# A graph network with two expert layers: degree sums moved from the first dispatch into the first expert chunks, and expert rows stored in node order

**Profile.** One profiled execution on the slowest core, in us unless ns is written; L12 is line 12 of the kernel. 1 busy time (PEld: TensorE's weight loads), 2 busy tenths in 40 slices (PEclk: granted clock), 3 DMA queues, 4 the chain that ended last, 5 costly groups with the idle time before them and its releaser, 6 DMA issues. The chain is left out here.

```text
span 4649.2 us, 76917 instructions
## 1 busy us (share of the span) xinstructions
PE 3304.4 (71%) x18703; PEld 2534.2 (55%) x18704; DVE 2340.2 (50%) x5426; ACT 851.8 (18%) x2471; POOL 2424.5 (52%) x2307
## 2 busy tenths in 40 slices
PE   5487887878788847169970466666666699926999
PEld 4254554545454746159970244444444489925998
DVE  7677878778883669123334344444444361121222
ACT  0122333223331300023320000000000034402332
POOL 0277777777775559750017577777777500022111
PEclk9688999889899855589995677777777799967999
DMA  2655556664442650322226433333333431163111
GB/s 92 217 152 155 156 151 169 172 175 129 131 126 67 160 182 0 124 75 70 70 86 220 135 105 106 106 106 105 106 106 106 87 119 48 46 227 116 54 54 45
DMA packets 524342, 541.38 MB, mean 116 GB/s; under 512 B 188297, under 2 KB 438202, under 8 KB 523386
## 3 DMA queue, kind: packets, MB, share of 16 engines
q0 software_dynamic: 104784, 270.32, 20.2%
q1 hardware_dynamic: 254144, 146.49, 11.9%
q10 hardware_dynamic: 165226, 122.43, 8.8%
HBM read 407.47 MB, written 131.48 MB: 116 GB/s over the span
## 5 line engine op out<-in xcount | busy, mean ns | idle before, releaser
L1589 POOL DMA_INDIRECT e_rows<-xn,e_rec x832 | 920.4, 1106 | 444.2 <-issue 228.8
L1670 PE MATMUL e_pa<-e_rows,e_pick 128*128 x1928 | 712.1, 527 | 575.1 <-DVE e_pick L1614 555.1
L1589 POOL DMA_INDIRECT e_rows<-y,e_rec x868 | 822.5, 948 | 310.9 <-issue 226.0
L1670 PEld LDWEIGHTS e_pa<-e_rows,e_pick 128*128 128x128 f32 x1928 | 464.3, 260 | 822.5 <-issue 749.7
L1670 PE MATMUL e_pa<-e_msg,e_pick 128*128 128x256 f32 x1856 | 581.1, 440 | 217.7 <-DVE e_msg L1610 216.3
L1670 PEld LDWEIGHTS e_pa<-e_msg,e_pick 128*128 128x128 f32 x1856 | 345.5, 207 | 427.2 <-DVE e_msg L1610 259.9
L1614 DVE TENSOR_SCALAR e_pick<-node_ids,e_rec 128x128 f32 x964 | 294.9, 369 | 472.3 <-SPq L1545 241.0
L2217 PE MATMUL x_po<-w,x_ht 128*128 x1744 | 402.9, 379 | 0.0
L1362 ACT ACTIVATE so_pick_lo<-iota,so_minus_lo 128x128 bf16<-128x128 f32 x832 | 249.8, 387 | 623.7 <-PE so_py L1377 436.8
L1659 PE MATMUL e_pe<-w_edge,e_attr 64*128 64x256 f32 x1856 | 353.8, 461 | 2.1 <-DVE so_moved L913 2.1
L2217 PEld LDWEIGHTS x_po<-w,x_ht 128*128 128x128 f32 x1744 | 319.1, 190 | 36.8
(11 more groups left out here) (296 smaller groups left out, 4729.6 us busy)
## 6 DMA issues: line engine op xcount, KB each, us to landing
e_attr<-in_attr_pairs ACTq DMA_DIRECT2D x464, 64.0 KB
xs<-zeros ACTq DMA_DIRECT2D x28, 516.0 KB
x_x<-xs SPq DMA_DIRECT2D x56, 258.0 KB, 2.7
e_rows<-y,e_rec POOLq DMA_INDIRECT x868, 2.8
xs<-zeros ACTq DMA_DIRECT2D x53, 256.0 KB
x_x<-xs SPq DMA_DIRECT2D x106, 128.0 KB
ys<-x_y ACTq DMA_DIRECT2D x106, 128.0 KB
so_ids<-ids_src ACTq DMA_DIRECT2D x64, 208.0 KB
```

Source lines behind the costliest of these rows:

```text
L1589: pool.indirect_dma_start(out=rows[:, u, k], out_offset=None, in_=table, in_offset=bass.IndirectOffsetOnAxis(ap=rb[:, u, k, row_word:row_w ...
L1670: last = nc.tensor.matmul(pa[u % 2][:, 0:D], pick[:, u % 2, k], moving, start=k == 0, stop=k == PAIR - 1)
```

**Starting point.**

| | us |
|---|---|
| median of 3 runs | 4648.41 (4645.75 to 4648.86) |
| the profiled execution | 4651.1 |
| span of its trace | 4649.2 |
| TensorE busy | 3304.4 (71%) |
| GpSimd busy | 2424.5 (52%) |
| VectorE busy | 2340.2 (50%) |
| ScalarE busy | 851.8 (18%) |

**Computes.**

```python
edge_index = jnp.stack([src, dst])                 # 6250 nodes, 106250 edges, 256 features
x = x + L0_gnn(layernorm(x), edge_index, edge_attr_64, ...)
x = x + L0_ffn(layernorm(x), ...)                  # 8 experts, hidden 512, every node goes to its top 2
x = x + L1_gnn(layernorm(x), edge_index, edge_weight, ...)
x = x + L1_ffn(layernorm(x), ...)                  # 8 experts, hidden 1024, top 1

def L0_ffn(x, Wg, bg, W1, b1, W2, b2):
    _, idx = top_k(x @ Wg + bg, 2)
    mask = one_hot(idx, 8).sum(axis=-2)
    h = gelu(einsum('td,edh->teh', x, W1) + b1)
    y = einsum('teh,ehd->ted', h, W2) + b2
    return einsum('ted,te->td', y, mask)

def L1_gnn(h, edge_index, w, W, b, W1, b1, W2, b2):
    # rows and columns of edge_index, and a self loop of weight 1 for every node
    deg = segment_sum(w, row)
    dinv = where(deg > 0, rsqrt(deg), 0)
    msgs = (h @ W)[col] * (dinv[row] * w * dinv[col])
    h7 = segment_sum(msgs, row) + b
    return relu(h7 @ W1 + b1) @ W2 + b2
```

**Modification.** Three things. The edge columns are padded from 832 to 848, 8 for each of the 106 expert chunks, and `Degrees` becomes a set of calls that `experts` makes: VectorE makes the one-hots of slot s at the end of its stage s, TensorE multiplies slot s-1 at the end of its stage s, and the roots and the store of `dinv` follow behind the last chunk. The dispatch now takes a separate source for each of the two choices, writes the row's address in node order behind its 256 words (rows of 260 words, loaded twice), and the experts store each chunk's rows with an indirect scatter by GpSimd to that address. The merge "m0" then reads two plain tensors in node order on SyncE's queue, and the last scatter parts run beside it and no longer beside the experts.

```diff
+DEG_STEP = -(-COLS // CHUNKS0)
+DEG_COLS = CHUNKS0 * DEG_STEP
...
+    def vector_slot(self, dve, g, u):
+
+        nc, pairs_of = self.c.nc, BUCKETS // TWICE
+        if not (static(g) and g < 2):
+            dve.wait_ge(self.multiplied, g - 1)
+        j = bass.ds(g * DEG_STEP, DEG_STEP)
+        nc.vector.tensor_tensor(self.tile[:, u].rearrange("p c (t i) -> p c t i", i=TWICE),
+                                self.tile_of[:].rearrange("p (t i) -> p t i", i=TWICE).unsqueeze(1).broadcast_to([P, DEG_STEP, pairs_of, TWICE]),
+                                self.src_tile[:, j].unsqueeze(2).broadcast_to([P, DEG_STEP, pairs_of, TWICE]), ALU.is_equal).then_inc(self.made, 1)
+        nc.vector.tensor_tensor(self.node[:, u], self.node_of[:], self.src_node[:, j].unsqueeze(1).broadcast_to([P, P, DEG_STEP]), ALU.is_equal)
+        dve.wait_ge(self.made, g + 2)
+        many = [P, DEG_STEP, 3, pairs_of, TWICE]
+        nc.vector.tensor_tensor(self.weighted[:, u].rearrange("p c f (t i) -> p c f t i", i=TWICE),
+                                self.tile[:, u].rearrange("p c (t i) -> p c t i", i=TWICE).unsqueeze(2).broadcast_to(many),
+                                self.weights[:, j].unsqueeze(3).broadcast_to(many), ALU.mult).then_inc(self.weighted_done, 1)
+
+    def tensor_slot(self, pe, g, u):
+
+        nc = self.c.nc
+        pe.wait_ge(self.weighted_done, g + 1)
+        for j in range(DEG_STEP):
+            last = nc.tensor.matmul(self.pd[:, 0:3 * BUCKETS], self.node[:, u, :, j], self.weighted[:, u, j].rearrange("p f t -> p (f t)"),
+                                    start=static(g) and g == 0 and j == 0, stop=False, skip_group_check=True)
+        last.then_inc(self.multiplied, 1)
...
 def experts(...)
@@ tensor
                     last.then_inc(down, 1)
+                if degrees is not None and runs(s - 1):
+                    degrees.tensor_slot(pe, s - 1, 1 - u)
             stages(pe, body)
+            if degrees is not None:
+                degrees.tensor_finish(pe)
@@ vector
                     nc.vector.tensor_scalar(rows_at[:, bass.ds(s, 1)], code, slots[:, bass.ds(s, 1)], None, ALU.max).then_inc(noted, 1)
+                if degrees is not None and runs(s):
+                    degrees.vector_slot(dve, s, u)
+            if degrees is not None:
+                degrees.vector_start(dve)
             stages(dve, body)
+            if degrees is not None:
+                degrees.vector_finish(dve)
...
 def program(...)
-        xs = [c.dram("xs0", [CHUNKS0 * P, D], FP32), c.dram("xs1", [CHUNKS1 * P, WHOLE], FP32)]
-        ys = [c.dram("ys0", [CHUNKS0 * P, D], FP32)]
+        xs = [c.dram("xs0", [CHUNKS0 * P, ADDRESSED], FP32), c.dram("xs1", [CHUNKS1 * P, WHOLE], FP32)]
+        ys = [c.dram("ys0", [CHUNKS0 * P + TOP0 * NODES_PAD, D], FP32)]
...
-            with ExitStack() as ctx_d:
-                degrees = Degrees(c, ctx_d, deg, dinv, dinv_row, ident, iota)
-
-                def while_dispatching(block):
-                    fetch.finish(block)
-                    degrees.beside(block)
-                dispatch(c, "d0", rows["xn1"], place0, TOP0, xs[0], beside=while_dispatching)
-            experts(c, "x0", xs[0], ys[0], CHUNKS0, expert, ident, HID0, w1, None, w2, b2,
-                    beside=lambda b: scatter.part(b, "x0", SORTS))
+            degrees = Degrees(c, ctx_f, deg, dinv, dinv_row, ident, iota)
+            dispatch(c, "d0", rows["xn1"], place0, TOP0, xs[0], beside=fetch.finish, rows_id=rows_id)
+            experts(c, "x0", xs[0], ys[0], CHUNKS0, expert, ident, HID0, w1, None, w2, b2, slots=slots, degrees=degrees)
...
-            rows_pass(c, "m0", rows["x1"], ys[0], place0, TOP0, x_out=rows["x2"], norm=(eps, dinv, rows["y2"], None, None, agg))
+            in_order = [ys[0][CHUNKS0 * P + k * NODES_PAD:CHUNKS0 * P + (k + 1) * NODES_PAD, :] for k in range(TOP0)]
+            rows_pass(c, "m0", rows["x1"], in_order, None, TOP0, x_out=rows["x2"], norm=(eps, dinv, rows["y2"], None, None, agg), in_order=True,
+                      beside=lambda b: scatter.part(b, "m0", SORTS))
```

More of the change, by code:

```diff
@@ L51 @@
 TWICE = 2
-DEG_TILE, DEG_NODE, DEG_WEIGHT, DEG_LEN = 0, 2 * COLS, 3 * COLS, 9 * COLS
 PIECES = 6
@@ L74 @@
 CHUNKS1 = -(-((NODES_PAD * TOP1 + EXPERTS * (P - 1)) // P) // 2) * 2
+DEG_STEP = -(-COLS // CHUNKS0)
+DEG_COLS = CHUNKS0 * DEG_STEP
+DEG_TILE, DEG_NODE, DEG_WEIGHT, DEG_LEN = 0, 2 * DEG_COLS, 3 * DEG_COLS, 9 * DEG_COLS
 REC0 = 2
@@ L989, in _ @@
             deg, pieces = self.deg, self.pieces
-            nc.scalar.activation(deg[:, DEG_TILE:DEG_NODE].rearrange("p (c i) -> p c i", i=TWICE),
+            act.wait_ge(set_up, 1)
+            nc.scalar.activation(deg[:, DEG_TILE:DEG_TILE + 2 * COLS].rearrange("p (c i) -> p c i", i=TWICE),
                                  self.tiles[1].unsqueeze(2).broadcast_to([P, COLS, TWICE]), ACT.Copy)
-            nc.scalar.activation(deg[:, DEG_NODE:DEG_WEIGHT], pieces[:, :, SRC_NODE], ACT.Copy)
-            nc.scalar.activation(deg[:, DEG_WEIGHT:].rearrange("p (c f i) -> p c f i", f=3, i=TWICE),
+            nc.scalar.activation(deg[:, DEG_NODE:DEG_NODE + COLS], pieces[:, :, SRC_NODE], ACT.Copy)
+            nc.scalar.activation(deg[:, DEG_WEIGHT:DEG_WEIGHT + 6 * COLS].rearrange("p (c f i) -> p c f i", f=3, i=TWICE),
                                  pieces[:, :, WEIGHT:WEIGHT + 3].unsqueeze(3).broadcast_to([P, COLS, 3, TWICE]), ACT.Copy).then_inc(doubled, 1)
@@ L1002, in _ @@
             nc.vector.memset(self.one[:], 1.0)
+            for first, n in ((DEG_TILE, 2), (DEG_NODE, 1), (DEG_WEIGHT, 6)):
+                nc.vector.memset(self.deg[:, first + n * COLS:first + n * DEG_COLS], 0.0)
             nc.vector.memset(hit, 0.0).then_inc(set_up, 1)
@@ L1843, in __init__ @@
         self.tile_of = c.sb(ctx, "dg_tile_of", [P, BUCKETS], BF16)
[L1844 to L1847, removed]
+        self.node_of = c.sb(ctx, "dg_node_of", [P, P, DEG_STEP], BF16)
+        self.node = c.sb(ctx, "dg_node", [P, 2, P, DEG_STEP], BF16)
+        self.tile = c.sb(ctx, "dg_tile", [P, 2, DEG_STEP, BUCKETS], BF16)
+        self.weighted = c.sb(ctx, "dg_weighted", [P, 2, DEG_STEP, 3, BUCKETS], BF16)
         self.deg = c.sb(ctx, "dg_deg", [P, 4, TILES], FP32)
@@ L1854, in __init__ @@
         self.pt = c.ps(ctx, "dg_pt", [P, 512])
-    def beside(self, block):
-        nc = self.c.nc
[L1859 to L1930, removed]
@@ new lines, in start @@
+    def start(self):
+        c = self.c
+        self.made = c.sem("dg_made")
+        self.weighted_done = c.sem("dg_weighted")
+        self.multiplied = c.sem("dg_multiplied")
+        self.small = c.sem("dg_small")
+        self.root = c.sem("dg_root")
+        self.stored = c.sem("dg_stored")
+        self.src_tile = self.inputs[:, DEG_TILE:DEG_NODE].rearrange("p (c i) -> p c i", i=TWICE)
+        self.src_node = self.inputs[:, DEG_NODE:DEG_WEIGHT]
+        self.weights = self.inputs[:, DEG_WEIGHT:].rearrange("p (c f i) -> p c f i", f=3, i=TWICE)
@@ new lines, in vector_start @@
+    def vector_start(self, dve):
+        nc = self.c.nc
+        nc.vector.tensor_copy(self.node_of[:], self.iota[:, 0:P].unsqueeze(2).broadcast_to([P, P, DEG_STEP]))
+        nc.vector.tensor_copy(self.tile_of[:], self.iota[:, 0:BUCKETS]).then_inc(self.made, 1)
+        dve.wait_ge(self.made, 1)
+    def vector_slot(self, dve, g, u):
[12 more added lines that the diff above has]
+                                self.weights[:, j].unsqueeze(3).broadcast_to(many), ALU.mult).then_inc(self.weighted_done, 1)
@@ new lines, in tensor_slot, with vector_finish, then @@
+    def tensor_slot(self, pe, g, u):
[5 more added lines that the diff above has]
+        last.then_inc(self.multiplied, 1)
+    def vector_finish(self, dve):
+        nc, N, small = self.c.nc, DEG_COLS // DEG_STEP, self.small
+        n = [0]
+        def then(ins):
+            n[0] += 1
+            ins.then_inc(small, 1)
+            dve.wait_ge(small, n[0])
+        dve.wait_ge(self.multiplied, N)
+        then(nc.vector.tensor_scalar(self.deg[:, 0], self.pd[:, 0:TILES], 1.0, None, ALU.add))
+        then(nc.vector.tensor_tensor(self.deg[:, 1], self.deg[:, 0], self.pd[:, BUCKETS:BUCKETS + TILES], ALU.add))
+        then(nc.vector.tensor_tensor(self.deg[:, 2], self.deg[:, 1], self.pd[:, 2 * BUCKETS:2 * BUCKETS + TILES], ALU.add))
+        nc.vector.tensor_scalar(self.pos[:], self.deg[:, 2], 0.0, None, ALU.is_gt)
+        then(nc.vector.tensor_scalar(self.deg[:, 3], self.deg[:, 2], 1e-30, None, ALU.max))
+        dve.wait_ge(self.root, 1)
+        then(nc.vector.reciprocal(self.inv[:], self.sd[:]))
+        then(nc.vector.tensor_tensor(self.dinv[:], self.inv[:], self.pos[:], ALU.mult))
+        dve.wait_ge(self.multiplied, N + 1)
+        then(nc.vector.tensor_copy(self.by_tile[:], self.pt[0:TILES, 0:P]))
@@ new lines, in scalar_finish, with tensor_finish @@
+    def scalar_finish(self, act):
+        act.wait_ge(self.small, 4)
```

(18 more changed lines are left out.)

**Outcome.** Faster: a run takes 2.8% less time than it did.

The changed kernel took 4520.2 us (median of 4 runs, 4518.1 to 4520.38), the kernel before 4648.64 us beside it (4645.75 to 4653.34). The ratio is 0.9722 with a 95% interval of 0.9705 to 0.9739: 128 us less. The forecast was 4596 us with a range of 4550 to 4645.

What follows compares the result with a forecast made beforehand. The dispatch was taken as held by VectorE's one-hots, the expert chunks then as bound by VectorE: -137 dispatch, +100 experts, +5 tail, -20 merge make -52 us, so 4596 us, range 4550 to 4645.

Steps and rivals of the forecast that it cites:

- the cost in the experts: Expert chunks: the degree work moved there adds 0.95 us per chunk, +100 us, and 5 us for the degrees' tail.
- the gain in the merge: First merge: node order frees GpSimd from 98 gathers, but bytes are the same and DMA already moved 227 GB/s; 20 us saved.
- The dispatch: First dispatch: without the degrees' one-hots beside it, its 98 scatters need 116 us instead of 237.9 + 42.9; 137 us saved.
- The allowance that the prediction took off: First dispatch: twice the loading and a start to pay reduce the saving from 165 us to 137.
- 1.18 us for a scatter: First dispatch: pace of unhindered scatters, from 34 GpSimd instructions in 40 us; 98 scatters then need 116 us.
- VectorE may be the tighter one: Expert chunks: VectorE needs 4.4 to 4.9 us per chunk with the one-hots, where TensorE needs 4.3.
- 5 us of tail: End of the experts: the degrees' tail adds 5 us.
- the 0.56: Expert chunks: TensorE's 8 added degree products at about 0.07 us each make 0.56 us per chunk, 59 us over 106.
- the 1.4 to 1.6: Expert chunks: VectorE's one-hots for 8 columns take 1.4 to 1.6 us per chunk.
- the idle ahead of each weight copy: Expert chunks: VectorE's 0.5 to 1.0 us of idle there was counted in its 4.4 to 4.9 us per chunk.
- The strongest way to be slower: Experts: one-hots hold up GpSimd's indirect stores, 5.7 us per chunk, +209 us, kernel about 4705 us; slower at all 0.11.

**Why the prediction was wrong.**

The direction was right and the size was not: 52 us were forecast, 128 came. The main cause of the outcome is the stall of the first dispatch, 141.8 us, in which VectorE's one-hots for the degree sums kept GpSimd's scatters back and which the change took away. The merge gave 61.5 us more, and the degrees and the new store cost 68.4 us in the experts. Two terms carry the miss: the cost in the experts was put 36.6 us too high, and the gain in the merge 41.5 us too low.

**The dispatch: right.** The prediction said that VectorE's one-hots kept GpSimd's scatters back and counted 137 us saved; the dispatch fell from 294.7 to 152.9 us, 141.8. With the degrees alone moved, and rows, sources and merge as before, the dispatch fell to 151.5 us and the kernel from 4652.29 to 4572.27 us, so it was not the new rows. The allowance that the prediction took off, 28 of 165 us for twice the loading and a start, came out about right by luck: loading the rows twice cost no more than 1.4 us (152.9 against 151.5), while 1.18 us for a scatter was too little. Two of the 34 instructions in 40 us were copies of addresses, and the scatters came every 0.96 + 0.30 = 1.26 us, 124 us for 98 instead of 116. What in the one-hots does it was shown by two kernels that keep the degrees beside the dispatch and differ only in where three FP32 tiles lie: with them in PSUM no scatter took over 1.01 us beside a VectorE that was fully busy; with them in SBUF, so that each operation reads two inputs there, one scatter lasted 318.2 us. In the kernel before one lasted 144.8 us and ended 0.86 us behind the last one-hot.

**The experts: the wrong bound.** The step that failed is that VectorE would set the pace of a chunk ("VectorE may be the tighter one"), with 0.95 us more per chunk and 5 us of tail, 105 us in all; 68.4 came. VectorE ends each chunk with the addition of a bias. From the first bias of the stage to the last a chunk takes (2333.49 - 1886.9) / 105 = 4.253 us after and (2415.10 - 2025.2) / 105 = 3.713 before: +0.54 us, close to the 0.56 that the prediction had worked out for TensorE's 8 added products at full clock (the granted clock is 1.00 there) and then put aside. With the degrees alone moved a chunk took 4.252 us, with the store and the merge alone 3.712: the whole step is that of the degrees, and the new store adds nothing to a chunk.

The one-hots took 1.66 us a chunk (2101.21 to 2102.87 in one), near the 1.4 to 1.6 that were forecast (from a set for 16 columns every 2.86 us; by the starts in the timeline it was 2.94), and VectorE, busy for 72 us of 100, still waited for TensorE's product for 1.00 us a chunk on the mean. What was counted too much is the rest. The sizes that the prediction names for VectorE, 1.4 to 1.6 us of one-hots, 1.45 of copies and sums and 0.5 to 1.0 of idle, come to 3.35 to 4.05 us, less than the 4.3 for TensorE; what lifts them to 4.4 to 4.9 is the address step and register loads, which have no size there, and the address step took 0.20 us. And the idle ahead of each weight copy was added to the new work as if it were work: it shrank from 80.1 to 20.7 us over the stage.

106 x 0.54 = 57 us are the products; most of the other 11 us lie at the end of the stage. There GpSimd's last indirect store started at 2335.35 us, took 0.98, and the merge's first load was issued only at 2347.50, 11.2 us later, where before it was issued 2.8 us behind the last bias (2415.10 + 0.42 to 2418.3). With the store and merge alone, and the degrees not in the experts, the stage grew by 11.2 us as well.

**The merge: mis-sized.** The prediction said that the bytes are the same and that the DMA already moved 227 GB/s at a share of 0.7, so 20 us; 61.5 came. The share was read as a ceiling. The trace before said otherwise: the 98 gathers took 1.10 us each on the mean (0.95 at the median), with 0.30 us between, their idle time was put down to "issue" and to the copy of addresses and none of it to the DMA, so GpSimd set the pace at 107.6 + 33.5 = 141 us. With plain loads from SyncE's queue the DMA moved 356 GB/s, and the stage took 99.0 us, with VectorE busy 30.16 us of 40 in its middle. With the store and the plain merge alone it took 101.3 us. Whether the order of the rows in DRAM has a part in it beside the plain loads was not tried.

**The strongest way to be slower: did not come.** It had VectorE's one-hots hold up GpSimd's new store in every chunk, to 5.7 us per chunk. They do hold GpSimd up, but by little: its copy of 128 addresses took 0.59 us on the mean beside the one-hots, and 0.19 in the same stage with the store and the merge alone; the store's issue took 1.18 us on the mean, and 1.14 there without any one-hots. The period was 4.25 us: each chunk leaves VectorE idle for a while, in which GpSimd can get through, and nothing waits for a store for two chunks.

**What to carry to other kernels.**

Look for one GpSimd DMA instruction that lasts as long as a run of VectorE work beside it: there the two don't overlap, whatever the phase was arranged for, and VectorE's work is better spread over a stage that leaves it gaps. An operand in PSUM freed the scatters too, but not for free: as tried here, with FP32 tiles, the one-hots took 1.56 us for 4 columns where they had taken 2.94 for 16, and the kernel was slower than before (4701.6 us). When work moves into a stage, charge it to the engine that has no gap there, and don't add an engine's idle time between operations to the new work as if it were work. A DMA share of 0.7 was no ceiling while gathers came back to back on GpSimd: the same bytes moved faster by plain loads.

**What was not expected of the hardware.**

A VectorE operation with two inputs in SBUF holds up GpSimd's indirect DMA in plain FP32 too. In the merge after, where GpSimd scatters beside VectorE's FP32 additions, the timeline (start, length) shows it for single operations:

```profile
2357.03 0.96 POOL L1834 DMA_INDIRECT rec<-sorted,dest  x1 [0.30 <-issue]
2358.04 2.03 DVE L276 TENSOR_TENSOR m_r<-m_r 128x1792 f32<-128x1792 f32 x1 [21.26 <-DMA m_r<-ys]
2358.30 2.60 POOL L1834 DMA_INDIRECT rec<-sorted,dest  x1 [0.31 <-issue]
2360.10 2.02 DVE L286 TENSOR_TENSOR m_z<-m_r,m_x 128x1792 f32<-128x1792 f32 x1
```

The scatter that began 0.26 us behind the addition took 2.60 us and ended 0.83 us behind the addition's end, while the second addition ran; the one ahead of it took 0.96. All ten scatters that began while one of these additions ran ended 0.82 to 0.84 us behind its end; the others of this merge took 0.96 to 0.98 us, also beside VectorE's other operations. So the scatter shown got off in the step between two additions, 0.03 us. In the dispatch before the one-hots leave no such step: their mean lengths add up to 565 + 1215 + 1398 ns = 3.18 us, and a set came every 2.94 us (1872.35 to 1875.29), so each begins before the last has ended. That this is why one scatter could wait 144.8 us through some 150 operations is argued from these numbers and was not tried.

The Trainium skill, "SBUF — State Buffer", section "Who interferes with whom", says that a VectorE operation with at most one SBUF input, outside the 2-port modes, leaves GpSimd alone; the run with the tiles in PSUM agrees, 1.01 us for the longest scatter. The same section says that a tensor_tensor with both inputs in SBUF contends with GpSimd's reads of SBUF, and infers that it does not stall the making of a DMA's descriptors, as that needs the write side. An indirect scatter takes its addresses from a tile in SBUF (`d_at`), and the measurement goes with the contention and against the inference: 318.2 us for one scatter beside nothing but such operations. That the read of the addresses is what waits was not tried by itself.

The other surprise is the price of ending a phase with GpSimd's indirect DMA. From the end of the last store to the next phase's first load it is 11.2 us in the changed kernel and 11.3 in the one with the store and merge alone (2428.35 + 0.98 to 2440.59); the kernel before, whose experts stored from ScalarE's queue, issued that load 2.8 us behind the last bias. The ends of the stages, first in the changed kernel, then in the one before:

```profile
2335.35 0.98 POOL L2276 DMA_INDIRECT ys<-x_y,x_at  x1 [0.81 <-POOL x_at L2273]
2347.50 0.39 SPq L247 DMA_DIRECT2D m_x<-x  x1
```

```profile
2415.10 0.42 DVE L2284 TENSOR_TENSOR x_y<-x_po,b 128x256 f32<-128x256 f32 x1 [1.30 <-PE x_po L2217]
2418.31 1.00 SPq L245 DMA_DIRECT2D m_x<-x  x2
```

It is not the new merge that does it: the first dispatch ends with scatters in the kernel before as well, and there 10.4 us pass to the first load of the experts (2003.63 + 0.96 to 2014.96), as in the changed kernel (1864.24 + 0.96 to 1875.59). What fills this time stays open. In each of these kernels the phase waits for its last stores to land, but GpSimd's stores in the second experts landed 2.4 to 2.9 us behind their issue.
